# Mixer input stage: three taps folded into the products, signal rows straight from TensorE, a scale from a bound of the weights

## The diff under test

The three taps are multiplied into the weights once: `W[k] = w_in * sf_w[:, k]`, split into a high and a low part in fp32r (`PARTS` has the three pairs of parts that are multiplied). The transposed rows are split in the same way and kept with two columns of zeros ahead, and tap k is a product over rows shifted by k. For x1 and v the rows are the stationary operand and 256 weight columns move, so that the result has time on the partitions, as `VT` wants it; bias and edge terms are one more product with `IND` and `BR`. For x0 the weights are stationary and 512 columns move. The per-channel scale comes once from a bound of the weights and is multiplied into the weights of v. GpSimd has only clears left. Input loads, the clearing of the slot tables (in four pieces each) and the Toeplitz loads are in another order.

```diff
-                with pool.Fori(0, B) as b:
-                    ...
-                    pool.tensor_tensor(VV, TAP[:, 1, :], TAP[:, 2, :], ALU.mult).then_inc(vv_ready, 1)
-                    ...
-                    pool.tensor_tensor(X0T[:, bass.ds(b * L, L)], TAP[:, 0, :], X0TMP[:], ALU.add).then_inc(x0_done, 1)
+                def rows_half(b, h):
+                    pe.wait_ge(xhi_ready, 2 * b + h + 1)
+                    pe.wait_ge(xlo_ready, 2 * b + h + 1)
+                    if b:
+                        pe.wait_ge(x1_ready, 2 * b + h - 1)
+                        pe.wait_ge(vv_ready, 2 * b + h - 1)
+                    for j in range(HT * h, HT * h + HT):
+                        to = pV[:, TC * j:TC * j + TC]
+                        pe.matmul(to, IND[:, P:2 * P] if j else IND[:, 0:P], BR[:], start=True, stop=False)
+                        for k in range(3):
+                            for xp, wp in PARTS:
+                                last = pe.matmul(to, XNT[:, b % 2, xp, P * j + k:P * j + k + P], W[:, wp, k, D:3 * D],
+                                                 start=False, stop=k == 2 and (xp, wp) == PARTS[-1])
+                    last.then_inc(half_ps, 1)
+                def columns_half(b, h):
+                    ...
+                    for k in range(3):
+                        for xp, wp in PARTS:
+                            last = pe.matmul(pX0[:, FREE * h:FREE * h + FREE], W[:, wp, k, 0:D],
+                                             XNT[:, b % 2, xp, FREE * h + k:FREE * h + k + FREE],
+                                             start=k == 0 and (xp, wp) == PARTS[0], stop=k == 2 and (xp, wp) == PARTS[-1])
+                    last.then_inc(x0_ps, 1)
+                for b in range(B):
+                    rows_half(b, 0)
+                    rows_half(b, 1)
+                    if b + 1 < B:
+                        ...
+                        transpose_x(b + 1)
+                    if b == 0:
+                        pe.wait_ge(fl_chain, 1)
+                    for h in range(2):
+                        columns_half(b, h)
+                    if b < 3:
+                        ...
+                        filter_layer(b + 1, pT)
+            # ScalarE
+                for b in range(B):
+                    if b + 1 < B:
+                        norm(b + 1)
+                    if b < 3:
+                        filter_sin(b)
+                    first_factor(b, 0)
+                    signal_high(b, 0)
+                    first_factor(b, 1)
+                    if b + 1 < B:
+                        columns_high(b + 1, 0)
+                    signal_high(b, 1)
+                    if b + 1 < B:
+                        columns_high(b + 1, 1)
                     for h in range(2):
+                        gate_columns(b, h)
+            # VectorE, ahead of the batches: bounds(), edges(), edge_columns(), scaled_weights(), low_weights(), low_rows()
+                def columns_low(b, h):
+                    dve.wait_ge(xhi_ready, 2 * b + h + 1)
+                    at = slice(2 + FREE * h, 2 + FREE * h + FREE)
+                    nc.vector.tensor_tensor(XNT[:, b % 2, 1, at], pT[:, FREE * h:FREE * h + FREE],
+                                            f32(XNT[:, b % 2, 0, at]), ALU.subtract).then_inc(xlo_ready, 1)
+                def signal(b, h):
+                    ...
+                    nc.vector.tensor_tensor(VV[:], v_half(h)[:, :, D:TC], X1[:], ALU.mult).then_inc(vv_ready, 1)
+                def signal_low(b, h):
+                    dve.wait_ge(vhi_ready, 2 * b + h + 1)
+                    nc.vector.tensor_tensor(VT[:, 1, HT * h:HT * h + HT, b, :], VV[:],
+                                            VT[:, 0, HT * h:HT * h + HT, b, :], ALU.subtract).then_inc(vlo_ready, 1)
+                for b in range(B):
+                    if b + 1 < B:
+                        norm(b + 1)
+                    if b in (1, 2):
+                        filter_argument(b, pT)
+                    if b == 3:
+                        filter_rows()
+                    signal(b, 0)
+                    ch = sums(b + 2) if b + 2 < B else None
+                    signal_low(b, 0)
+                    signal(b, 1)
+                    if b + 1 < B:
+                        columns_low(b + 1, 0)
+                    signal_low(b, 1)
+                    if b + 1 < B:
+                        columns_low(b + 1, 1)
+                    if ch:
+                        stats(b + 2, ch)
```

More of the change, by code:

```diff
@@ L45 @@
 N_VEC_DMAS = 1 + 3 + 4 + 3 + 6
-N_W_DMAS = 6 + 2
+N_W_DMAS = 6 + 4
 N_FILLS = 4
+FILLS = 4
+BROWS = 35
+ARG_STEPS = 5
 TWO_PI = 2.0 * math.pi
@@ L62, in constants @@
     decay = (np.exp(-t[None, :] * deltas[:, None]) + np.float32(SHIFT)).astype(np.float32)
+    ind = np.zeros((BROWS, 2 * P), np.float32)
+    for r in (0, P // 4):
+        ind[r] = 1.0
+        ind[r + 1, 0] = ind[r + 2, 1] = 1.0
     e = np.arange(NE, dtype=np.float32)
@@ L646, in build_mixer @@
             XN = sb1("XN", [P, TB, D])
[L647 to L653, removed]
+            X1, VV = sb1("X1", [P, HT, D]), sb1("VV", [P, HT, D])
+            XNT, W = sb1("XNT", [P, 2, 2, L + 2], F32R), sb1("W", [P, 2, 3, 3 * D], F32R)
+            BR, IND = sb1("BR", [BROWS, TC], F32R), sb1("IND", [BROWS, TC], F32R)
+            edge, colv, bound = sb1("edge", [P, 6, 3]), sb1("colv", [P, 2, BROWS]), sb1("bound", [P, 5, 2])
+            diag = sb1("diag", [P, P], BF16)
+            st = sb1("st", [P, TB, 6])
+            sm = sb1("sm", [P, 4, TB])
+            early = VT[:].rearrange("p h j b d -> p (h j b d)").bitcast(F32)
+            sf_all = early[:, 0:9 * D].rearrange("p (c k) -> p c k", k=3)
+            W3 = early[:, 9 * D:18 * D].rearrange("p (k c) -> p k c", k=3)
+            w_in = early[:, 18 * D:21 * D]
+            ind_raw = early[0:BROWS, 21 * D:21 * D + TC]
             temp = toep[:, RING - 1].rearrange("p c h x -> p (c h x)").bitcast(F32)
@@ L683, in build_mixer @@
+            n_chain, xn_ready, xnt_ps, xhi_ready, xlo_ready = (sem1(n) for n in (
+                "n_chain", "xn_ready", "xnt_ps", "xhi_ready", "xlo_ready"))
+            half_ps, x1_ready, vv_ready, vhi_ready, vlo_ready, x0_ps, x0_done = (sem1(n) for n in (
+                "half_ps", "x1_ready", "vv_ready", "vhi_ready", "vlo_ready", "x0_ps", "x0_done"))
             block = c1.enter_context(nc.Block(no_gpsimd_drain=True))
-            ORDER = (1, 2, 0)
             @block.sync
             def _(sp):
-                for par in range(2):
-                    sp.dma_start(U[:, par], u[par]).then_inc(u_landed[par], 16)
+                sp.dma_start(U[:, 0], u[0]).then_inc(u_landed[0], 16)
+                sp.dma_start(ident[:], ins["c_ident"]).then_inc(consts_in, 16)
@@ L712, in load_u, with clear @@
                     sp.dma_start(U[:, b % 2], u[b]).then_inc(u_landed[b % 2], 16)
-                load_u(2)
+                q = NE * CAP // P // FILLS
+                def clear(n, k):
+                    sp.dma_start(scr[n].rearrange("(p q) d -> p q d", p=P)[:, q * k:q * k + q],
+                                 keep["empty"][:].unsqueeze(1).broadcast_to([P, q, ROW])).then_inc(keep["cleared"], 16)
+                for b in range(2, 6):
+                    load_u(b)
+                    clear("slots1", b - 2)
+                load_u(6)
                 sp.wait_ge(frow_ready, 1)
                 sp.dma_start(scr["filt"], fparts).then_inc(consts_in, 16)
-                load_u(3)
                 sp.wait_ge(consts_in, 16 * N_VEC_DMAS + 16)
-                for r in range(RING):
+                load_toeplitz(sp, 0, 0)
+                load_u(7)
+                for r in range(1, RING):
                     load_toeplitz(sp, r, r)
[L722 to L727, removed]
+                for k in range(FILLS):
+                    clear("slots2", k)
             @block.gpsimd
@@ L763, in filter_layer, with transpose_x @@
                         pe.wait_ge(fl_ready, n)
[L764 to L768, removed]
+                    pe.matmul(into[0:outs, 0:FL], w, x, start=True, stop=True).then_inc(fl_ps, 1)
+                def transpose_x(b):
                     pe.wait_ge(xn_ready, 2 * b + 2)
-                    if not free:
-                        pe.wait_ge(vt_ready, b - 1)
@@ new lines, in columns_half @@
+                def columns_half(b, h):
+                    if b:
+                        pe.wait_ge(x0_done, 2 * b + h - 1)
+                    for k in range(3):
[4 more added lines that the diff above has]
+                    last.then_inc(x0_ps, 1)
@@ L810, in _ @@
[L810 to L815, removed]
-                    pe.wait_ge(xnt_ready, 2 * b + 6)
-                    transpose_v(b)
-                    project(b + 2, range(3))
-                transpose_v(B - 2)
-                pe.wait_ge(vt_ready, B)
-                transpose_v(B - 1)
+                pe.wait_ge(w_landed, 16 * N_W_DMAS)
@@ new lines, in _ @@
```

(220 more changed lines are left out.)

185 lines of the change are left out of this document (39 added, 146 removed).

## The computation

```
up = (u @ w_in + b_in).transpose(0, 2, 1)            # u: normed rows, 8 x 1024 x 128; w_in: 128 x 384
uc = conv_general_dilated(up, sf_w[:, None, :], (1,), [(2, 2)], feature_group_count=3 * d)[..., :l] + sf_b
x0, x1, v = jnp.split(uc, 3, axis=1)                 # three causal taps per channel, then three groups of 128
v = v * x1
y = irfft(rfft(v, n=2 * l) * rfft(k, n=2 * l))[..., :l]    # k: a filter from a small sine network
v = y + v * filt_bias
out = (v * x0) @ w_out + b_out
```

## Baseline

| what | value |
|---|---|
| time, median of 3 runs | 1305.98 us (1302.47 to 1306.09) |
| the profiled execution's own time | 1307.18 us |
| its span in the profile | 1305.4 us |
| TensorE busy, whole span | 992.7 us (76%) |
| VectorE busy | 990.7 us (76%) |
| ScalarE busy | 677.5 us (52%) |
| GpSimd busy | 471.3 us (36%) |

### One profiled run, no edit

The page is one execution under the profiler, slowest core; times in us unless marked ns, Lnnn a source line. Parts: engine busy times, 40 slices in busy tenths (PEclk is TensorE's granted clock), DMA queues, the critical chain, the costliest instruction groups (busy, mean ns, idle before and its releaser), DMA issues. The chain is left out here.

```text
span 1305.4 us, 20997 instructions
## 1 busy us (share of the span) xinstructions
PE 992.7 (76%) x6233; PEld 790.7 (61%) x6233; DVE 990.7 (76%) x2691; ACT 677.5 (52%) x1124; POOL 471.3 (36%) x380
## 2 busy tenths in 40 slices
PE   4353534665677289953999999999999999818994
PEld 1132324665566167742788888888888888616773
DVE  5889877554777379964578888888888888647994
ACT  2465651000333189962555555555555556208994
POOL 0354652000156507772121323232323233321767
PEclk9676766766766599985999999999999999959998
DMA  2093944995522143332000111111010000035231
GB/s 72 7 186 81 191 71 77 199 198 125 160 71 83 44 171 110 110 127 60 9 17 1 34 32 32 32 30 29 29 29 29 29 20 20 19 97 169 89 96 47
DMA packets 121426, 98.90 MB, mean 76 GB/s; under 512 B 8417, under 2 KB 108590, under 8 KB 121384
## 3 DMA queue, kind: packets, MB, share of 16 engines
q1 hardware_dynamic: 112252, 85.96, 27.7%
q0 software_dynamic: 8192, 11.90, 2.9%
q10 hardware_dynamic: 940, 0.54, 0.2%
HBM read 69.05 MB, written 34.47 MB: 79 GB/s over the span
## 5 line engine op out<-in xcount | busy, mean ns | idle before, releaser
L1542 POOL TENSOR_TENSOR b_sf<-b_h,b_sk 128x512 f32<-128x512 f32 x64 | 88.0, 1375 | 350.4 <-DVE b_h L1777 350.3
L1210 POOL DMA_INDIRECT x<-e_o,e_token x64 | 84.2, 1316 | 60.6 <-DVE e_o L1356 42.1
L1568 PE MATMUL b_pH<-b_xih,b_Wh_high 128*128 128x512 f32 x256 | 103.6, 405 | 0.0
L1069 PE MATMUL pY<-VG,toep 128*128 128x64 f16 (+4 forms) x1920 | 70.1, 204 | 42.7 <-DVE VG L1054 35.2
L1347 DVE TENSOR_TENSOR e_htl<-e_hf,e_hth 128x512 fp32r<-128x512 f32 x128 | 86.1, 690 | 19.1 <-ACT e_hth L1296 18.9
L1568 PE MATMUL b_pZ<-b_xih,b_Wz_high 128*128 128x512 f32 x256 | 99.9, 390 | 0.0
L1568 PE MATMUL b_pH<-b_xih,b_Wh_low 128*128 128x512 f32 x256 | 99.9, 390 | 0.0
L1568 PE MATMUL b_pZ<-b_xih,b_Wz_low 128*128 128x512 f32 x256 | 99.8, 390 | 0.0
L1568 PE MATMUL b_pH<-b_xil,b_Wh_high 128*128 128x512 f32 x256 | 99.7, 390 | 0.0
L1568 PE MATMUL b_pZ<-b_xil,b_Wz_high 128*128 128x512 f32 x256 | 99.7, 389 | 0.0
L1210 POOL DMA_INDIRECT out<-e_o,e_token x64 | 74.0, 1157 | 61.2 <-DVE e_o L1356 46.1
(11 more groups left out here) (274 smaller groups left out, 2965.1 us busy)
## 6 DMA issues: line engine op xcount, KB each, us to landing
toep<-filt_rows SPq DMA_DIRECT2D x16, 1408.0 KB, 17.0
slots<-empty SPq DMA_DIRECT2D x2, 4224.0 KB, 38.7
w1f<-in_L_ffn_W SPq DMA_DIRECT2D x32, 256.0 KB, 3.1
w2f<-in_L_ffn_W SPq DMA_DIRECT2D x32, 256.0 KB, 2.9
e_rows<-slots SPq DMA_DIRECT2D x2, 3696.0 KB, 14.5
U<-in_L_attn_a_u SPq DMA_DIRECT2D x8, 512.0 KB, 4.1
o_rows<-in_L_attn_a_u SPq DMA_DIRECT2D x8, 512.0 KB, 4.6
x<-o_rows SPq DMA_DIRECT2D x8, 512.0 KB, 3.3
```

The source lines that it names most:

```text
L1069: last = pe.matmul(pY[r][:, c, B * d:], toep[:, r, c, k, x0 - P * d:x0 - P * d + P], VG[:, r, v, c, 0:B * (TB - d)], start=d == 0 and (k, ...
L1210: pool.indirect_dma_start(out=out, out_offset=bass.IndirectOffsetOnAxis(ap=token[:, par, j:j + 1], axis=0), in_=O[:, par, j, :], in_offset ...
L1542: pool.tensor_tensor(SF[:, m, :], H[:, par, m, :], SK[:, par, m, :], ALU.add).then_inc(s_done, 1)
L1568: last = pe.matmul(dst, w[i], x[j], start=start and n == 0, stop=stop and n == len(PARTS) - 1)
```

## Forecast, written ahead of the run

The prediction took VectorE to bound the input stage before and TensorE after; first product at 28 us, plus 138 us and 2 us, starts the convolution near 168 us, 36 us earlier: 1270 us, 8 in 10 between 1254 and 1292.

## Timing with the edit

Faster: a run takes 2.7% less time than it did.

The kernel takes 1269.78 us in the median (1269.0 to 1270.85) against 1306.03 us before: 36.25 us less, ratio 0.9733 with the 95% interval [0.9713, 0.9753]. The profiled execution has a span of 1267.4 us against 1305.4 us.

What follows compares the result with a forecast made beforehand.

Steps and rivals of the forecast that it cites:

- VectorE sets the pace before: Input stage before: VectorE, busy 9.50 and 8.52 of 10 us in two stretches while TensorE idles, sets the pace.
- Small steps of 1650 ns fall to about 0.17 us once GpSimd is silent: Input stage: eight-column steps taking 1650 ns fall to about 0.17 us like their neighbours, with GpSimd silent.
- TensorE becomes the limit, at nearly full clock: Input stage after: TensorE limits over VectorE's 11 to 12 us and ScalarE's 7 to 8 us per batch; nearly full clock.
- 16.7 us of products per batch: TensorE in the input stage, per batch: 80 x 0.14 + 18 x 0.23 + 8 x 0.17 = 16.7 us.
- The convolution starts near 168 us: End of input stage: first product about 28 us, batches and filter layers 138 us, tail 2 us; convolution 36 us earlier.
- Everything behind moves along unchanged: Behind the input stage: everything after the convolution's start moves along with its 36 us, otherwise unchanged.
- The way to end slower: Input stage: loads unhidden or clock near 0.5, batch 25 us or more, total about 1340 us; slower had chance 0.08.

## Review

### Why the prediction was right, and where its steps were off

The forecast was 1270 us (1254 to 1292); the kernel took 1269.78 us. The main cause of the 36 us is that VectorE, and its waiting behind GpSimd, no longer sets the pace of the input stage. In the kernel before, short VectorE steps that met a GpSimd pass were held until that pass ended: in one batch three steps of one or eight columns took 2.06, 1.75 and 2.22 us instead of 0.16 to 0.17 us. With the taps of x0 alone left out on GpSimd in the kernel before, and all of VectorE's own work kept, the kernel took 1267.06 us instead of 1305.25 us. With three passes per batch put back on GpSimd that nothing depends on, it took 1297.46 us. So some 30 of these 38 us are the holding; what the rest is was not separated. The change ends this twice: it silences GpSimd, and it moves the taps to TensorE, which then sets the pace. Within the change the second is enough: with GpSimd kept busy by passes of its own, the changed kernel still took 1269.22 us. What taking the tap passes alone off VectorE would bring, with GpSimd working as before, was not tested.

- *VectorE sets the pace before.* Right by the trace, but the reason was weighed wrongly. The forecast listed four tap passes, the maximum and the scale steps first and the lengthened small steps as one item more. The lengthened steps alone were worth about as much as the whole change: over the stage the three averaged 1.65, 1.16 and about 1.86 us, which is 4.2 us per batch too much or 33 us in eight batches. With the maximum and the scale steps of seven batches left out of the kernel before, the convolution started only 1.7 us earlier, because other small steps were held in their stead.
- *Small steps of 1650 ns fall to about 0.17 us once GpSimd is silent.* Right: 171 ns.
- *TensorE becomes the limit, at nearly full clock.* Right. It was busy for 10.00 of 10 us in every window from 30 to 160 us, with a granted clock of 1.00, where before it was 0.50 in a window in which TensorE was busy for a third. With 192 of its products left out, the kernel took 15.4 us less.
- *16.7 us of products per batch.* This term was mis-sized, by errors of opposite sign. A 256-column product costs 0.12 us and not 0.14 us; the forecast had divided the busy time of another layer's weight loads by their count. Eight transposes took 0.8 us (58.94 to 59.74 us) and not 1.36 us. The bias product, one in each group of ten, has a stationary operand of 35 rows between products with 128; it costs about 0.5 us and not 0.14 us. Together a batch takes 17.7 us without a filter layer and up to 18.7 us with one, from the first product of x0 in one batch to that in the next. With the 35 rows padded with zeros to 128 the kernel took 1246.43 us, 23.4 us less. The Trainium skill, TensorE: Matmul & The Clock Gate, section "LDWEIGHTS (loading the stationary operand)", says that the time of a weight load goes by its columns and not by its rows. The records of the loads agree, 186 ns in the mean for 35 rows and 189 to 192 ns for 128. The group of ten products was slower with the 35 rows all the same, 1.58 us against 1.18 us.
- *The convolution starts near 168 us.* It started at 172.53 us, 4.5 us late. The first product came 2 us earlier than forecast, at 25.75 us, and the eight batches with the filter layers took 145 us instead of 138 us. About 2 us of that are the first two groups of ten, which took 2.73 and 2.48 us.
- *Everything behind moves along unchanged.* This step failed. The first expert layer took 142.7 us instead of 148.7 us, with the same code. That made up for the 4.5 us by luck, so the total came out closer than its parts. In four kernels with the old input stage or a variant of it this layer took 147.1 to 149.5 us, in four with the new one 142.7 to 145.1 us. GpSimd's indirect transfers into `x` took 1316 ns each before and 1189 ns after, and over these eight kernels the layer's time goes with them: 142.7 to 143.3 us where they took 1188 to 1192 ns, 145.1 and 147.1 us at 1227 and 1235 ns, 148.7 to 149.5 us at 1302 to 1316 ns. What shortened them wasn't tested.
- *The way to end slower*, with the weight loads in the open or the clock near 0.5, did not come about: the granted clock stayed at 1.00 and the loads hid behind 256 columns, except for those around the bias product.

### What to carry to other kernels

When short VectorE steps end together with a GpSimd pass beside them, taking other VectorE work away may only move the wait to the next step; passes on GpSimd that nothing depends on show what the holding costs. In a stream of products, look at the distance between starts and not at the mean duration. Here one product with another number of stationary rows stood out, and padding it with zeros made it about four times cheaper.

### What the runs showed of the hardware that was not expected

- A product with 35 stationary rows between products with 128 cost about 0.5 us instead of 0.12 us. Its load began together with the product; on 128 rows it began 0.12 us ahead. The group of ten went from 1.58 to 1.18 us.
- GpSimd held at most one VectorE step for each pass of 1024 columns. With the scale steps taken away from the kernel before, four eight-column steps took 1.86 to 2.31 us, each about as long as the pass beside it. Not held were the reduction over 1024 columns and the one-column steps that read a single tensor: in the kernel before they took 1.22 us and 0.15 to 0.16 us, and ended while a pass of 1.89 or 2.35 us ran on.
- The first products of the input stage ran at about half pace (with six products after each bias product 1.65 us for the six, later 0.97 us) while the granted clock of that stretch reads 1.00. With these smaller groups it lasted for the whole first batch, and otherwise for its first two groups. Why is open.
- Code that was not touched moved by microseconds: in the kernel before with one scale for all batches, the convolution started 1.7 us earlier but the whole took 11 us more, with VectorE standing up to 3.0 us at a time in the recurrent layer (0.3 us before) and nothing in the profile that it waited for.
